# Gated layer: values as products of rounded parts, and a new order of GpSimd's and ScalarE's work

### Which function is being tuned?

```python
dt = softplus(hidden @ Win.T + dt_bias); g = -dt * exp(A_log_bias)
G = cumsum(g, axis=-1)                              # within a chunk of 128
scores = einsum('bhnid,bhnjd->bhnij', rope(q), rope(k))
decay = where(causal, exp(G[..., :, None] - G[..., None, :]), 0.0)
y = einsum('bhnij,bhnjd->bhnid', scores * decay, v * dt) + (state carried from the chunk before)
y = y / sqrt(mean(y * y) + eps) * gnorm_w
gate = hidden @ Wg.T
y = y * (gate * sigmoid(gate))
out = y.reshape(B, L, H * D) @ Wo.T
```

### What does the change do?

The value products use m = high + low and v = high + low, with three products each (high by high, high by low, low by high). ScalarE makes three high parts of lM between two functions of the gate, GpSimd the high and low part of v and three low parts of lM. GpSimd takes the squares' low parts of the step before first, then the decay mask, then the weight chunks, then the low parts of the gated rows, and then the new low parts. In odd groups three chunks (9, 11, 13) now stand together at b = 1, where chunk 13 came after the gated rows. ScalarE takes the norm of the step before ahead of the decay. The rows for a ninth group are no longer loaded, and the last layer norm writes to the decay's buffer.

```diff
--- before.py
+++ after.py
@@ -86,11 +86,11 @@
     t["tf"] = {s: (0, 4 * SOFTMAX[s]["turns"], 0) for s in soft}
     t["te"] = {s: (0, 2 * SOFTMAX[s]["turns"], 0) for s in soft}
     t["td"] = {s: (0, 2 * SOFTMAX[s]["turns"], 0) for s in soft}
-    for n, k in (("pq", 1), ("pk", 1), ("pg", 1), ("rq", 1), ("rk", 2), ("dex", 2), ("dsel", 1), ("ps", 3), ("mm", 3),
+    for n, k in (("pq", 1), ("pk", 1), ("pg", 1), ("rq", 1), ("rk", 2), ("dex", 2), ("dsel", 1), ("ps", 3), ("mm", 3), ("mh", 3), ("ml", 3), ("vs", 1),
                  ("py", 2), ("ge", 2), ("gl", 1), ("ge1", 1), ("gt", 2), ("sq", 2), ("sqh", 2), ("ql", 2), ("pss", 2), ("lnb", 2), ("rs", 2), ("zz", 2), ("ff", 2),
                  ("fh", 2), ("fl", 2)):
         t[n] = {"l1a": (0, k, 0)}
-    t["gb"] = {"l1a": (32, 32, 0)}
+    t["gb"] = {"l1a": (32, 32, -32)}
     for names in OPENED.values():
         for n in names:
             t[n]["init"] = 1
@@ -332,8 +332,18 @@
         ones65 = sb("ones65", P, BF16, 65)[:, :]
         stage = sb("stage", 2 * DIM)[:, :].rearrange("p (s n) -> p s n", s=2)
         with nc.sbuf_tensor("sq_low_room", [P, 4608], F32):
-            with nc.sbuf_tensor("sq_low", [P, 1024], F32R) as sq_low_t:
-                sql = sq_low_t[:, :]
+            with nc.sbuf_tensor("m_low", [P, 1536], F32R) as m_low_t:
+                lMl = m_low_t[:, :]
+                sql = lMl[:, 0:1024]
+        with nc.sbuf_tensor("m_high_room", [P, 3072], F32):
+            with nc.sbuf_tensor("m_high", [P, 1536], F32R) as m_high_t:
+                lMh = m_high_t[:, :]
+        with nc.sbuf_tensor("v_low_room", [P, 8448], F32):
+            with nc.sbuf_tensor("v_low", [P, 256], F32R) as v_low_t:
+                lvl = v_low_t[:, :]
+        with nc.sbuf_tensor("v_high_room", [P, 10192], F32):
+            with nc.sbuf_tensor("v_high", [P, 256], F32R) as v_high_t:
+                lvh = v_high_t[:, :]
         with nc.sbuf_tensor("sq_high_room", [P, 7168], F32):
             with nc.sbuf_tensor("sq_high", [P, 1024], F32R) as sq_high_t:
                 sqh = sq_high_t[:, :]
@@ -444,6 +454,9 @@
         wq1 = (pair(wC, 0, KT, DIM), pair(wA, 0, KT, DIM))
         wk1 = pair(wA, 5120, KT, P)
         wv1 = pair(wC, 4096, KT, 2 * P)
+
+        def v_low(g, b):
+            return wA[:, 4096 + b * 256:4096 + (b + 1) * 256] if g % 2 else lvl
         wg1 = pair(wC, 6144, KT, DIM)
         wo1 = pair(wC, 10240, GH, DIM)
         fhl = wC[:, 14336:16384].rearrange("p (s c h t) -> p s c h t", s=2, c=TT, h=GH)
@@ -885,6 +898,19 @@
                     E.need("fh", c + 1)
                     E.sig(pool.tensor_tensor(fcol(1, c), lrs[:, c * 512:(c + 1) * 512], f32(fcol(0, c)), ALU.subtract), "fl")
 
+            def low_parts(g, b):
+
+                E.to(L, g * BATCH + b)
+                E.need("py", 0)
+                E.need("rk", 2)
+                v = lvs[:, b, :] if g % 2 else lv
+                E.link(pool.tensor_copy(lvh, v))
+                E.sig(pool.tensor_tensor(v_low(g, b), v, f32(lvh), ALU.subtract), "vs")
+                for j in range(3):
+                    E.need("mh", j + 1)
+                    at = slice(j * 512, (j + 1) * 512)
+                    E.sig(pool.tensor_tensor(lMl[:, at], lM[:, at], f32(lMh[:, at]), ALU.subtract), "ml")
+
             def group(g):
 
                 def main(b):
@@ -897,7 +923,7 @@
                             E.need("dex", 0)
                         E.link(pool.tensor_copy(gs_, GG[:, :, g * GH:(g + 1) * GH]))
                     E.need("gb", 0)
-                    E.need("mm", 0)
+                    E.need("py", 0)
 
                     E.sig(pool.affine_select(out=ldd, in_=lgb, compare_op=ALU.is_ge, fill=-3.0e38, base=0,
                                              pattern=[[0, 2 * GH], [1, P]], channel_multiplier=-1), "dsel")
@@ -912,27 +938,24 @@
 
                 for b in range(BATCH):
                     step = g * BATCH + b
+                    if step:
+                        lows(step - 1)
                     main(b)
                     if b == 0:
-                        weights(g - 1, step - 1, "pg", 1, 7)
+                        weights(g - 1, step - 1, "pg", 1, *((7, 9) if g % 2 == 0 else (7,)))
                     if b == 1:
                         weights(g - 1, step - 2, "out", 2, *((11,) if g % 2 == 0 else (9,)))
                     if b == 2:
                         weights(g, step - (3 if g else 2), "pq", 1, 1)
                     if step:
-                        lows(step - 1)
-                    if b == 0 and g % 2 == 0:
-                        weights(g - 1, step - 1, "pg", 1, 9)
+                        rests(step - 1)
+                    low_parts(g, b)
                     if b == 1:
-                        weights(g - 1, step - 2, "out", 2, *((13,) if g % 2 == 0 else (11,)))
+                        weights(g - 1, step - 2, "out", 2, *((13,) if g % 2 == 0 else (11, 13)))
                     if b == 2:
                         weights(g, step - (3 if g else 2), "pq", 1, 3)
                     if g == GROUPS - 1 and b > 1:
                         straight("b2a", 2 * b - 3, 2 * b - 2)
-                    if step:
-                        rests(step - 1)
-                    if b == 1 and g % 2:
-                        weights(g - 1, step - 2, "out", 2, 13)
                     if b == BATCH - 1:
                         weights(g, step, "pg", 1, 5)
                     if g == GROUPS - 1 and 0 < b < BATCH - 1:
@@ -1191,8 +1214,8 @@
                         E.need("dex", 2)
                         if b < 3:
                             load_rows(g, b + 1)
-                        else:
-                            load_rows((g + 1) & (GROUPS - 1), 0)
+                        elif g < GROUPS - 1:
+                            load_rows(g + 1, 0)
 
                     def gate(b):
 
@@ -1204,6 +1227,10 @@
                                                  ACT.Exp, scale=-1.0), "ge")
                         E.need("ge", 2)
                         E.sig(act.activation(lsg, lsg, ACT.Ln, bias=1.0), "gl")
+
+                        for j in range(3):
+                            E.need("mm", j + 1)
+                            E.sig(act.activation(lMh[:, j * 512:(j + 1) * 512], lM[:, j * 512:(j + 1) * 512], ACT.Copy), "mh")
                         E.need("gl", 1)
                         E.sig(act.activation(lsg, lsg, ACT.Exp, scale=-1.0), "ge1")
 
@@ -1216,9 +1243,9 @@
                             E.sig(act.activation(sqh[:, c * 512:(c + 1) * 512], lsq[:, c * 512:(c + 1) * 512], ACT.Copy), "sqh")
 
                     for b in range(BATCH):
-                        decay(b)
                         if b or not first_group:
                             norm(g * BATCH + (b - 1))
+                        decay(b)
                         if b or not first_group:
                             his(g * BATCH + (b - 1))
                         gate(b)
@@ -1254,7 +1281,7 @@
                     ins = dve.bn_aggr(mv[:, t, :], stats[:, t, :])
                 E.link(ins)
 
-            def ln_rows(nb):
+            def ln_rows(nb, rows=xn):
                 v, y, a, w = nw[:, 0, :], nw[:, 1, :], nw[:, 2, :], nw[:, 3, :]
                 E.link(dve.tensor_scalar(v, mv[:, :, 1], EPS, None, ALU.add))
 
@@ -1265,7 +1292,7 @@
                     E.link(dve.scalar_tensor_tensor(w, a, -0.5, v, ALU.mult, ALU.mult))
                     E.link(dve.scalar_tensor_tensor(y, w, 1.5, y, ALU.add, ALU.mult))
                 for t in range(TT):
-                    E.sig(dve.tensor_scalar(xn[:, t, :], x[:, xt(nb, t), :],
+                    E.sig(dve.tensor_scalar(rows[:, t, :], x[:, xt(nb, t), :],
                                             mv[:, t, 0:1], y[:, t:t + 1], ALU.subtract, ALU.mult), "xn")
 
             def ln_lo(slot, bank=6):
@@ -1694,8 +1721,10 @@
                             E.need("res", 2)
                             ln_moments(0)
                         if g == GROUPS - 1 and b == 3:
+                            E.to(l, step)
+                            E.need("dex", 2)
                             E.to(l, 0, "post")
-                            ln_rows(0)
+                            ln_rows(0, lgb.rearrange("p (t n) -> p t n", t=TT))
                         if b:
                             weights(*((g - 1, 12), (g, 2), (g, 4))[b - 1])
                         products(b)
@@ -1742,11 +1771,11 @@
             E = Eng(pe, "pec")
             E.begin()
 
-            def ln_T(bank=6):
+            def ln_T(bank=6, rows=xn):
                 for t in range(TT):
                     E.need("xn", t + 1)
                     for k in range(KT):
-                        ins = pe.transpose(PS[:, bank + t, k * P:(k + 1) * P], xn[:, t, k * P:(k + 1) * P], ident)
+                        ins = pe.transpose(PS[:, bank + t, k * P:(k + 1) * P], rows[:, t, k * P:(k + 1) * P], ident)
                     E.sig(ins, "lnT")
 
             def product(dst, terms, begun=False):
```

(18 more changed lines are left out.)

### What did one profiled run look like?

One profiled execution on the slowest core, in us unless ns is written; L12 is line 12 of the kernel. 1 busy time (PEld: TensorE's weight loads), 2 busy tenths in 40 slices (PEclk: granted clock), 3 DMA queues, 4 the chain that ended last, 5 costly groups with the idle time before them and its releaser, 6 DMA issues.

```text
span 2029.9 us, 37737 instructions
## 1 busy us (share of the span) xinstructions
PE 1878.6 (93%) x14840; PEld 1517.7 (75%) x14840; DVE 1329.5 (65%) x2554; ACT 1071.5 (53%) x1912; POOL 805.0 (40%) x1080
## 2 busy tenths in 40 slices
PE   5889996999999999999999999988999979799997
PEld 4767764887888888888888888766777757677765
DVE  6767772556677777777777877655655735767753
ACT  3435552545666656666666666642555544245542
POOL 6799993741333433443343435473000336000001
PEclk8979997989999999999999999998999999889998
DMA  3100000201121211212121212021000111000001
GB/s 110 36 2 3 3 3 15 67 11 35 42 63 52 63 43 52 63 52 63 47 68 53 61 50 58 21 68 47 2 2 2 42 34 42 1 3 3 3 2 42
DMA packets 45679, 72.49 MB, mean 36 GB/s; under 512 B 4768, under 2 KB 14112, under 8 KB 45504
## 3 DMA queue, kind: packets, MB, share of 16 engines
q1 hardware_dynamic: 35248, 52.05, 8.6%
q10 hardware_dynamic: 9776, 17.44, 3.0%
q0 software_dynamic: 480, 0.60, 0.1%
HBM read 67.44 MB, written 2.23 MB: 34 GB/s over the span
## 4 chain that ended last, share of the span: by engine, by line
PE 70%; POOL 14%; DVE 6%; issue 4%; ACT 3%; DMA 2%; ACTq 0%; POOLq 0%; SPq 0%; DVEq 0%
PE PS L1755 47%; POOL dq L838 6%; POOL dq L839 4%; PE PS L2146 3%; PE PS L2017 3%; PE PS L1905 3%; PE PS L1979 2%; PE PS L1961 2%; PE PS L2157 1%; PE PS L2160 1%; PE PS L2158 1%; PE PS L1771 1%; PE PS L1927 1%; PE PS L1999 1%; POOL wC L675 1%
## 5 line engine op out<-in xcount | busy, mean ns | idle before, releaser
L1755 PE MATMUL PS<-wC,xT 128*128 128x256 f32 (+2 forms) x1776 | 296.8, 321 | 10.8 <-DVE xT L1531 4.8
L1055 ACT ACTIVATE fa<-PS 128x384 f32<-128x384 f32 (+1 forms) x384 | 181.5, 526 | 223.6 <-PE PS L1982 222.2
L1755 PEld LDWEIGHTS PS<-wC,xT 128*128 128x128 f32 x1776 | 253.7, 195 | 35.4 <-issue 13.2
L1433 DVE TENSOR_REDUCE small<-PS 128x3 f32<-128x384 f32 (+1 forms) x384 | 213.2, 598 | 68.9 <-PE PS L1961 67.3
L1755 PE MATMUL PS<-wC 128*128 128x512 f32 x768 | 188.6, 401 | 0.7 <-DVE wC L675 0.5
L674 POOL CAST wC<-stage 128x512 fp32r<-128x512 f32 x94 | 63.1, 671 | 300.7 <-PE PS L1755 231.5
L1755 PEld LDWEIGHTS PS<-wC 128*128 128x128 f32 x768 | 143.1, 188 | 47.0 <-issue 15.1
L886 POOL TENSOR_TENSOR wC<-fa,wC 128x512 fp32r<-128x512 f32 x64 | 89.4, 1417 | 191.1 <-ACT wC L1177 191.1
L799 POOL TENSOR_SCALAR small<-small 128x2 f32<-128x2 f32 x34 | 7.6, 224 | 358.8 <-DVE small L1305 318.5
L1755 PE MATMUL PS<-rt,wC 128*128 128x256 f32 x1152 | 147.1, 286 | 2.2 <-ACT fa L1168 2.2
L1755 PE MATMUL PS<-xT,wC 128*128 128x256 f32 x1152 | 149.1, 289 | 0.0
(11 more groups left out here) (279 smaller groups left out, 3991.7 us busy)
## 6 DMA issues: line engine op xcount, KB each, us to landing
fa<-scratch_G ACTq DMA_DIRECT2D x66, 256.0 KB, 4.2
stage<-in_w_l1a_q SPq DMA_DIRECT2D x32, 256.0 KB, 3.5
stage<-in_w_l1a_g SPq DMA_DIRECT2D x32, 256.0 KB, 3.1
stage<-in_w_l1a_o SPq DMA_DIRECT2D x32, 256.0 KB, 3.6
stage<-in_w_l1a_kv SPq DMA_DIRECT2D x17, 256.0 KB, 3.3
stage<-in_w_l2a SPq DMA_DIRECT2D x12, 256.0 KB, 2.8
stage<-in_w_l3a SPq DMA_DIRECT2D x12, 256.0 KB, 2.8
x<-in_x SPq DMA_DIRECT2D x4, 512.0 KB, 10.2
```

The costliest lines, as they stand in the source:

```text
L1055: E.sig(act.activation(V.pt[:, 2 * (i % 2) + j, 0:cols], PS[:, j, 0:cols], ACT.Exp, scale=c["scale"]), "pt")
L1433: E.sig(dve.tensor_reduce(nm[:, o_ % 2, 0:n, h:h + 1].rearrange("p t h -> p (t h)"), PS[:, 2 + j, 0:384 if c["causal"] else 512].rearrange ...
L1755: ins = pe.matmul(dst, a, b_, start=(i == 0 and not begun), stop=(i == len(terms) - 1), skip_group_check=True)
```

### How fast was the old version?

| | |
|---|---|
| median of 3 runs | 2032.34 us (2028.74 to 2035.46) |
| profiled execution | 2031.76 us |
| its span | 2029.9 us |
| TensorE busy, whole span | 1878.6 us (93%) |
| VectorE, ScalarE, GpSimd busy | 65%, 53%, 40% |
| steps of the gated layer, first to last value product | 485.7 to 1301 us |

### What was predicted before the run?

TensorE was taken to set the pace in the gated layer; 15 us gained, less 3 for the chain and 8 for GpSimd's order, plus 3 for squares first, gave 7 us off, taken as 9: 2023 us, range 2010 to 2036 us.

### Did it help?

New time over old: 1.041, so slower.

The changed kernel takes 2115.55 us (median of 4 runs, 2113.71 to 2118.67), the kernel before 2032.53 us beside it: 1.041 times as long, with a 95% interval from 1.0396 to 1.0423. The forecast was 2023 us, faster.

A forecast was written before the change was run, and what follows sets the result against it.

The forecast's parts named there:

- three chunks would stand ahead of the gated rows' low parts: GpSimd, one step of each odd group: output products start about 2 us late, four times, 8 us lost.
- strongest case for slower: Every odd step: split low parts and chunks delay outputs and values 1.5 us, 24 us, 2041 us; slower chance 0.16.
- The gain: TensorE's value products: nine rounded passes take 2.09 instead of 2.57 us, 0.48 us a step, 15 us over 32 steps.
- The chain of the new parts: ScalarE's three copies, then GpSimd's three low parts: some 0.2 us a step in odd groups, 3 us lost in all.
- The 3.0 us: TensorE's wait for the squares' low parts, claimed to be removed by GpSimd taking them first: 3 us gained.

### Why was the prediction wrong?

**Main cause.** In the changed kernel one chunk of output weights in each b = 1 step stands on GpSimd behind the new low parts. These wait for the step's decayed scores, while TensorE's output products, which come ahead of the value products, wait for the chunk. The seven steps with b = 1 (groups 1 to 7) grew by 62.9 us in sum, of 86.9 us between the two profiled spans (83.0 us between the medians). With that chunk alone put back ahead of the gated rows' low parts, and all rounded products kept, the kernel took 2056.85 us instead of 2115.55 us and the seven steps were 1.8 us shorter than before. With the changed order kept and the value products put back to fp32, it took 2072.39 us and the seven steps were 17.9 us longer than before: the place alone costs that much, and the new work in front of it makes it 62.9 us.

**Which step of the forecast failed.** It said that in odd groups three chunks would stand ahead of the gated rows' low parts and delay them by about 2 us, four times, 8 us in all. That misread the diff: only the first chunk stands there, the others after the new low parts. It also priced the delay by the gated rows only, and left out that the output product at b = 1 waits for chunks 0 to 12 in odd groups and 0 to 13 in even ones, of which GpSimd's last (11 and 13) stands behind the new low parts, so that both kinds of group are hit. TensorE waited for up to 8.62 us, and one such step went from 25.2 us to 35.3 us. The forecast's strongest case for slower, 1.5 us in every odd step and 2041 us, had the right engine but about a sixth of the size where it struck, and the wrong set of steps.

**The clock was a missing term.** After such a wait TensorE runs at half speed for a while, which the sum did not have. These are the busy times of the changed kernel in four stretches, columns PE, PEld, DVE, ACT, POOL, clock, DMA: output products without a wait before them, the first ones after a wait of 8.62 us, and the output products after 7.21 us of idling, cut into two stretches:

```profile
1051.14:1056.70 5.56, 5.56 (x26) 4.58 (x25) 2.44 (x8) 5.50 (x8) 4.70 (x6) 1.00 0.02 4
...
1084.35:1089.00 4.65, 4.65 (x11) 3.68 (x12) 0.00 (x0) 0.00 (x0) 1.37 (x2) 0.50 0.39 113
...
1202.14:1206.00 3.86, 3.86 (x10) 3.09 (x11) 0.00 (x0) 0.00 (x0) 0.00 (x0) 0.58 0.23 68
1206.00:1209.20 3.20, 3.20 (x15) 2.63 (x14) 0.69 (x1) 0.00 (x0) 0.00 (x0) 1.00 0.00 0
```

The 24 products take 5.56 us at the full granted clock of 1.00 (2.4 GHz), and 7.06 us when the first 3.86 us have 0.58, a mix of 1.2 and 2.4 GHz. The account of this step (group 6, b = 1) closes: 7.21 us of idling and 1.50 us of clock, less the 0.48 us that the value products were forecast to gain, give 8.2 us, and it grew by 8.5 us. The Trainium skill, page "TensorE: Matmul & The Clock Gate", section "What's actually happening", tells of an array clock of 1.2 GHz after idling and of 2.4 GHz when the array is busy; this trace agrees, with 0.50 granted right after the 8.62 us wait.

**The gain was mis-sized by little, and small.** Forecast were 0.48 us a step from nine rounded passes in place of three fp32 products. Steps of the even groups without a wait got 0.37 us (b = 3) to 0.46 us (b = 2; group 2 aside, where that step was 0.6 us longer than its like in the kernel before). With the fp32 products put back and the order kept, the same steps were within 0.02 us of before, so the gain is the products'. Outside the delayed steps, the 20 other steps after the first gained 4.4 us in sum (62.9, 11.4, 8.6, 3.2 and 5.2 less 86.9), where 0.48 us each would be 9.6 us. On the fp32 price, the Trainium skill, page "FP8 and Floating Point Precision", section "TensorE Precision Notes", says that a true fp32 product takes four passes; the 0.86 us from one to the next, against 0.23 us between rounded ones, agree within a tenth.

**What the other terms did.** The chain of the new parts (ScalarE's three copies, then GpSimd's three low parts) was forecast to cost 0.2 us in every odd-group step, 3 us in all. TensorE's marked waits for the last low part are 2.3 us, near that, but not evenly spread: the odd groups' steps b = 0 and b = 2 mostly gained 0.2 to 0.4 us, while b = 3 of groups 1, 3 and 5 waited up to 0.63 us each and are 0.4 us longer than before.

The 3.0 us that taking the squares' low parts first was to save did not come. In the kernel before, 2.7 us of them lay behind the last step, where GpSimd had been idle for 10.34 us and started as soon as ScalarE's rounded squares were there, so no order of GpSimd could save them. In the changed kernel TensorE waited 8.4 us for the squares' low parts, 4.74 us in the last step and 3.70 us behind it.

Not forecast were three more losses:

- The b = 0 steps of groups 2, 4 and 6, 11.4 us: chunks 7 and 9 now follow each other directly, chunk 9's load starts only when chunk 7 has left the staging slot, and the gates wait for it (3.13 us in group 6). With fp32 values in the same order these steps lost 14.1 us, so the added work is not what costs here.
- The last step, 8.6 us: the squares' low parts wait behind bias chunks that stand after the new low parts (4.74 us of TensorE's time), and the last layer norm on VectorE delays the products and their rounded copies (TensorE waits for 2.49 us; before, its longest wait ahead of the value products was 1.2 us).
- The first step, 3.2 us: no output products hide the copies there, the first value product starts 2.2 us later than before (487.9 for 485.7), and at half speed, since TensorE has waited for 5.61 us.

With the chunk of b = 1, chunk 7 and the last group's bias chunks all moved forward, the kernel took 2054.46 us, still 1.0105 times before: chunk 7's late load then held up the squares' low parts, TensorE waited up to 3.6 us for them, and the three b = 0 steps were 16.2 us longer than before. Whether the added work costs something at the group's edge in any order, and how much of these last 22 us a better order could recover, stays open.

### What carries over to other kernels?

When work is inserted in an engine's in-order list, ask of each item behind it who waits for it, and whether the inserted item waits for something that this waiter would otherwise have overtaken. Here 5 us of off-path work were harmless in most steps and cost 9 us where one late-consumed chunk stood behind them. Look up every wait of the bounding engine, not only those on the tiles that the change touches: the output products were not part of the diff.

Price an added wait on TensorE higher than its length (here waits of 3.45, 7.21 and 8.62 us cost 2.7, 1.5 and 2.4 us more), and count two-slot staging: a chunk that is split late also starts its successor's load late.

### What did the runs show of the hardware?

In the kernel with the changed order and fp32 values, a wait of 3.45 us was followed by output products that took 8.23 us up to the value products (1050.98 to 1059.21) in place of 5.55 (1078.37 to 1083.92 in the next step of the same kernel): 2.7 us lost on top of the wait. The granted clock was 0.50 from 1050.98 to 1056.00 and 0.88 from there to 1059.21, against 1.00 in the next step. In the changed kernel, after 8.62 us of waiting, they took 7.92 us (1084.35 to 1092.27), so a longer wait did not mean a longer slow stretch. A 128x512 product of rounded parts starts 0.23 us after the one before at the full clock.
